# Decoder kernel: another order of the side work in the last cross attention (scores for maxima in the first ten key tiles, the next batch's operands over four groups)

## The chip, the cores and the metric

The kernel runs on one core of one Trainium2 chip. It is a decoder of twelve sublayers, written as one program in which every engine has its own list of instructions and waits on semaphores. The metric is the device time in microseconds of one execution. The engines are TensorE (PE), VectorE (DVE), ScalarE (ACT), GpSimd (POOL) and SyncE (SP, which here only issues DMAs).

## The reference, cut to what matters

The change touches the eleventh sublayer alone, the cross attention of layer 3. Its input is x (4 batches, 512 queries, 256 features) and a context of 1601 rows of 256 features for each batch.

```python
def _L3_xattn_ref(q, k, v, Wq, bq, Wk, bk, Wv, bv, Wo, bo):
    NUM_HEADS, HEAD_DIM = 16, 16
    qh = (q @ Wq + bq).reshape(B, Sq, NUM_HEADS, HEAD_DIM).transpose(0, 2, 1, 3)
    kh = (k @ Wk + bk).reshape(B, Sk, NUM_HEADS, HEAD_DIM).transpose(0, 2, 1, 3)
    vh = (v @ Wv + bv).reshape(B, Sk, NUM_HEADS, HEAD_DIM).transpose(0, 2, 1, 3)
    scores = jnp.einsum('bhqd,bhkd->bhqk', qh, kh) * scale
    attn = jax.nn.softmax(scores, axis=-1)
    out = jnp.einsum('bhqk,bhkd->bhqd', attn, vh)
    return out.transpose(0, 2, 1, 3).reshape(B, Sq, QUERY_DIM) @ Wo + bo

x = _layernorm(x + _L3_xattn_ref(x, ctx_1024, ctx_1024, ...))
```

## The kernel before, in words

`l3_xattn` works through 16 groups: 4 batches of 4 quads p = 0 to 3, a quad being 4 of the 16 heads. Queries and keys are split into three bf16 parts, and a product of six pairs of parts is stacked on 96 rows of TensorE, so that bf16 matmuls give nearly f32 scores.

For a group g two things are done, in different groups' time:

- **Scores for maxima** (`scores`, matmul L3935, 32 entries a group: 4 heads x 4 query tiles x 2 halves of the keys). Each entry is two matmuls of 400 or 401 columns into two banks of PSUM, and one VectorE `reduce_max` over 800 or 802 columns (L4106). After the 32nd, `split_maxima` takes the negative maximum and splits it into three bf16 parts in five small VectorE operations (L4058 to L4066). The entry `negative` turns these by four matmuls (L3940), VectorE copies them to `below` (L4110), and three DMAs (L3839) write them as rows 96 to 98 of the group's queries.
- **Shifted scores, exponentials and values.** In the group's own time, 13 key tiles of 4 heads: `shifted` (matmul L3972, 512 columns, three banks in turn) gives the scores less the maximum, ScalarE takes `Exp` (L4032) into a ring of 8 tiles, and `values` (L3986, four f32 matmuls of 512 columns in four column groups of TensorE) adds a key tile's four heads into bank 7. The first `shifted` of a group waits for the DMAs of its `negative`.

The other entries are: `share` and `spread` (the reciprocals of the softmax sums of the group before, L3947, L3953, and the product into `oT`, L4117); `out` twice and `finish` for a batch that is done (L3959, L4122, layer norm; `finish` needs ScalarE's `Sqrt`, L4040, whose table is loaded before it and the one of `Exp` again after it); and the next batch's operands: `turn` x5 (transposes of x and the context, L3904, L3911), `parts` for two halves f of the features (`key` twice, L3920, `query`, L3923, with the stores of the three parts to DRAM), and `value` x7 (L3928).

All entries but `shifted`, `values`, the stores, `load` and `finish` are items: they use two slots of two banks in turn, so that TensorE may start an item only when VectorE has taken the last but one (`pe.wait_ge(item_taken, n - 2)`). For `key` and `query` ScalarE first writes the high part (L4024, L4021), VectorE then the rest (L4092, L4095), GpSimd the middle and low parts (L3859, L3861), and SP stores all three (L3818, L3824). `parts` has two buffers, so ScalarE waits before a piece for the store of the last but one.

The order of all of it is one list, made by `quad_plan(quads, kts)` at L1660, and every engine walks this list and does its own part of each entry. A group there is 14 x 4 = 56 places (13 key tiles and one more), numbered 0 to 55 below. At each of the first 52 stands a `shifted`, at each second place of a tile (5, 9, ... 53) the `values` of the tile before. Before the change the side entries (scores of the next group with `share` and `spread` among them, then the later ones) are spread evenly over all 56 places:

```python
        side = scores(g + 1) if g + 1 < G else []
...
        side += later
...
                upto = len(side) * (4 * kt + j + 1) // (4 * kts + 4)
                plan += side[done:upto]
```

There `later` holds, for quad 0, `out` and `finish` of the batch before, `turn` and the first half of `parts`; for quad 1 the second half of `parts`; for quad 2 `value`; for quad 3 nothing; and `negative` is put in at its third position, or at its end if it is shorter. At each group's start SP loads the operands of group g + 2 from DRAM (12 DMAs, L3835), after all stores so far.

Of the kernel before, what the change touches and what calls it, by code (L numbers as in the profile page):

```python
# [17 lines left out]
B, S, D = 4, 512, 256  # L18
# [1641 lines left out]
def quad_plan(quads, kts):  # L1660

    G = B * quads
    plan = []
    turn = lambda b: [("turn", b, i) for i in range(5)]
    key = lambda b, f: [("key", b, 2 * f), ("key", b, 2 * f + 1), ("query", b, f)]
    parts = lambda b, f: key(b, f) + [("store", b, 2 * f), ("store", b, 2 * f + 1), ("store_query", b, f)]
    value = lambda b: [("value", b, i) for i in range(7)]
    out = lambda b: [("out", b, 0), ("out", b, 1)]  # L1670
    scores = lambda g: [("scores", g, i) for i in range(4 * TT * 2)]
    plan += turn(0) + parts(0, 0) + parts(0, 1) + [("load", 0, 0), ("load", 1, 0), ("bias", 0, 0)]
    plan += value(0) + scores(0) + [("negative", 0, 0)]
    for g in range(G):
        b, p = divmod(g, quads)
        plan += [("load", g + 2, 0)] if g + 2 < G else []
        side = scores(g + 1) if g + 1 < G else []
        if g >= 1:
            side.insert(3, ("share", g - 1, 0))
            side.insert(6, ("spread", g - 1, 0))  # L1680
        later = []
        if p == 0 and b >= 1:
            later += out(b - 1) + [("finish", b - 1, 0)]
        if p == 0 and b + 1 < B:
            later += turn(b + 1) + parts(b + 1, 0)
        if p == 1 and b + 1 < B:
            later += parts(b + 1, 1)
        if p == 2 and b + 1 < B:
            later += value(b + 1)
        if g + 1 < G:  # L1690
            later.insert(min(2, len(later)), ("negative", g + 1, 0))
        side += later
        done = 0
        for kt in range(kts + 1):
            for j in range(4):
                if kt < kts:
                    plan.append(("shifted", g, 4 * kt + j))
                if j == 1 and kt >= 1:
                    plan.append(("values", g, kt - 1))
                upto = len(side) * (4 * kt + j + 1) // (4 * kts + 4)  # L1700
                plan += side[done:upto]
                done = upto
    plan += [("share", G - 1, 0), ("spread", G - 1, 0)] + out(B - 1) + [("finish", B - 1, 0)]
    return plan

# [135 lines left out]
def pair_plan(pairs, kts):  # L1841


    PAIRS = pairs
    G = B * PAIRS
    plan = []
# [1897 lines left out]
def l3_xattn(core, w, ctx_in):  # L3744
# [7 lines left out]
    LAST = kt_rows(M, KT - 1)  # L3752
    LOADS = 2 * len(STACK)
    plan = quad_plan(QUADS, KT)
    items, pieces = Counted(), Counted()
    for what, g, i in plan:
# [462 lines left out]
```

## Time and profile before

| what | value |
|---|---|
| median of 3 runs | 6393.2 us (6377.98 to 6394.25) |
| the profiled execution's own time | 6370.84 us |
| its span, first to last instruction | 6369.2 us |
| mean granted TensorE clock over the span | 0.848 |
| PE busy in the span | 4951.2 us (78%) |
| DVE busy in the span | 4013.2 us (63%) |
| ACT busy in the span | 3152.1 us (49%) |
| POOL busy in the span | 2594.5 us (41%) |

The profile is of one execution. Busy times are sums of instructions; a matmul's end is modelled, and matmuls overlap, so PE's busy share is no measure of how fast it works. The granted clock is 1.00 at 2.4 GHz and 0.50 at 1.2 GHz. Starts are in microseconds from the span's start. The sublayer that changes begins before 5246 us and its last group ends near 6202 us.

### The profile page before, as it was taken

What the parts mean: (1) busy time and instruction counts of PE and PEld (TensorE: products, weight loads), DVE (VectorE), ACT (ScalarE), POOL (GpSimd) and SP (SyncE); (2) the same over time, 40 slices, a digit from 0 to 9 for tenths busy, and PEclk for the clock granted to TensorE, in tenths of its full rate; (3) what the DMA queues carried; (4) which work ended last, traced back from release to release, by engine and by line L of the source; (5) the groups of instructions that cost most, each with busy time, mean ns of one, the idle gap of its engine ahead of it and who ended that gap; (6) DMA issues with size and microseconds to landing.
All of it is one profiled execution on the core that took longest, in us unless ns stands there. A gap on an engine that the chain in (4) does not pass through costs nothing. (4 is left out here: it accounts for less than half of the span.)

```text
span 6369.2 us, 88402 instructions
## 1 busy us (share of the span) xinstructions
PE 4951.2 (78%) x28856; PEld 2672.0 (42%) x28911; DVE 4013.2 (63%) x13714; ACT 3152.1 (49%) x4690; POOL 2594.5 (41%) x1354
## 2 busy tenths in 40 slices
PE   5888899999577677677677666669857758888987
PEld 3444433333234344444444444446644433333335
DVE  4564444444455699999999999732344456666641
ACT  2422122222133699899899888712112313555551
POOL 2001255455320689898888878620122031010000
PEclk8999999999788778687777667689978968999998
DMA  4400100000052111111011100030004414231200
GB/s 87 73 1 0 35 11 11 1 1 1 5 94 49 50 31 33 29 31 39 15 31 24 29 14 14 6 90 1 0 21 80 62 43 68 42 61 33 42 11 28
DMA packets 175866, 206.78 MB, mean 32 GB/s; under 512 B 49380, under 2 KB 156652, under 8 KB 172012
## 3 DMA queue, kind: packets, MB, share of 16 engines
q1 hardware_dynamic: 136548, 139.15, 9.7%
q10 hardware_dynamic: 38856, 61.95, 5.8%
q8 instruction: 231, 3.78, 0.3%
q14 instruction: 231, 1.89, 0.1%
HBM read 144.68 MB, written 55.49 MB: 31 GB/s over the span
## 5 line engine op out<-in xcount | busy, mean ns | idle before, releaser
L1283 DVE MAX8 l_candidates<-psum 128x8 f32<-128x95 f32 (+1 forms) x4352 | 888.7, 248 | 122.0 <-PE psum L1097 121.0
L1110 PE MATMUL psum<-ident,l_probs 128*128 128x128 f32 (+1 forms) x3328 | 659.6, 356 | 362.6 <-ACT l_probsT L1200 337.7
L1013 POOL TENSOR_TENSOR l_below<-l_exps,l_signs 128x1601 f32<-128x1601 f32 x256 | 801.2, 3130 | 303.6 <-ACT l_signs L1216 298.3
L1020 POOL TENSOR_TENSOR l_probs<-l_exps,l_kept_signs 128x1601 f32<-128x1601 f32 x256 | 801.7, 3132 | 1.9 <-ACT l_kept_signs L1223 1.9
L1110 PEld LDWEIGHTS psum<-ident,l_probs 128*128 128x128 f32 (+1 forms) x3328 | 508.5, 184 | 551.3 <-ACT l_probsT L1200 439.8
L4032 ACT ACTIVATE l_ring<-psum 128x512 f32<-128x512 f32 (+1 forms) x832 | 461.0, 597 | 367.4 <-PE psum L3972 366.2
L4106 DVE TENSOR_REDUCE l_maxima<-psum 128x2 f32<-128x800 f32 (+1 forms) x512 | 482.6, 987 | 141.8 <-PE psum L3935 138.1
L1967 POOL TENSOR_TENSOR l_sums<-l_sums,l_ring 128x1024 f32<-128x1024 f32 x192 | 451.0, 2349 | 284.9 <-ACT l_ring L2085 283.3
L1097 PE MATMUL psum<-l_ks,l_qs 96*128 96x512 bf16 (+1 forms) x1024 | 321.9, 456 | 266.7 <-ACT l_exps L1243 265.8
L2085 ACT ACTIVATE l_ring<-psum 128x1024 f32<-128x1024 f32 (+1 forms) x208 | 213.1, 1024 | 611.4 <-PE psum L2047 611.4
L1243 ACT ACTIVATE l_exps<-psum,l_negmax 128x1601 f32<-128x1601 f32 x256 | 408.6, 1596 | 147.1 <-DVE l_negmax L1275 145.5
L1292 DVE MAX8 l_next_best<-l_below 128x8 f32<-128x1608 f32 x256 | 467.8, 1827 | 9.9 <-POOL l_below L1013 9.4
L1200 ACT ACTIVATE l_probsT<-psum 128x1024 f32<-128x1024 f32 (+1 forms) x512 | 435.3, 850 | 6.9 <-PE psum L1110 6.9
L1216 ACT ACTIVATE l_signs<-l_exps,l_edge_exp 128x1601 bf16<-128x1601 f32 x256 | 418.9, 1636 | 8.3
L1223 ACT ACTIVATE l_kept_signs<-l_exps,l_bound 128x1601 bf16<-128x1601 f32 x256 | 415.0, 1621 | 1.4 <-POOL l_probs L1020 1.4
L2716 ACT ACTIVATE l_ring<-psum 128x512 f32<-128x512 f32 (+1 forms) x480 | 260.4, 570 | 294.3 <-PE psum L2655 262.2
L2147 DVE TENSOR_REDUCE l_maxima<-psum 128x2 f32<-128x802 f32 (+1 forms) x256 | 244.7, 987 | 227.8 <-PE psum L2013 226.0
L2771 DVE TENSOR_REDUCE l_maxima<-psum 128x4 f32<-128x1024 f32 (+4 forms) x260 | 268.2, 1056 | 167.4 <-PE psum L2608 163.4
L3935 PE MATMUL psum<-l_ks,l_qs 96*128 96x400 bf16 (+1 forms) x1024 | 287.0, 365 | 60.1 <-DVE l_whole L4095 25.2
L3972 PE MATMUL psum<-l_qs,l_ks 99*128 99x512 bf16 (+1 forms) x832 | 301.5, 403 | 31.9 <-DMA l_qs<-l_below 29.3
L1312 DVE MATCH_REPLACE8 l_candidates<-l_first,l_candidates 128x34 f32<-128x34 f32 (+4 forms) x1536 | 321.0, 209 | 0.3
L1097 PEld LDWEIGHTS psum<-l_ks,l_qs 96*128 96x128 bf16 x1024 | 98.6, 117 | 459.6 <-ACT l_exps L1243 226.6
(627 smaller groups left out, 9201.1 us busy)
## 6 DMA issues: line engine op xcount, KB each, us to landing
l_ks<-l_k_parts SPq DMA_DIRECT2D x384, 50.0 KB, 2.0
l_ks<-l_k_parts SPq DMA_DIRECT2D x96, 200.1 KB, 6.7
l_ks<-l_k_parts ACTq DMA_DIRECT2D x54, 256.0 KB, 9.1
l_ctx_rows<-ctx_dram SPq DMA_DIRECT2D x8, 1536.0 KB
l_k_parts<-l_parts SPq DMA_DIRECT2D x90, 128.0 KB
l_qs<-l_q_parts ACTq DMA_DIRECT2D x36, 256.0 KB, 14.7
l_v_kept<-l_v SPq DMA_DIRECT2D x4, 1872.0 KB, 6.4
l_k_parts<-l_parts SPq DMA_DIRECT2D x24, 300.0 KB, 3.9
```

What stands on the lines that cost most here:

```text
L1013: pool.tensor_tensor(best.below[:, 0:M], best.exps[:, n % EXPS], bufs.signs[:], ALU.mult).then_inc(below_ready, 1)
L1020: pool.tensor_tensor(best.probs[:, n % 2], best.exps[:, n % EXPS], bufs.kept_signs[:], ALU.mult).then_inc(probs_ready, 1)
L1097: last = t_.matmul(core.psum[:, chunk(c)], best.qs[0:ROWS, g % 2, q * P:(q + 1) * P], best.ks[0:ROWS, g % 2, chunk(c)], start=True, stop=True)
L1110: last = t_.transpose(core.psum[0:r, 4 * BANK + j * P:4 * BANK + (j + 1) * P], best.probs[:, n % 2, (kt + j) * P:(kt + j) * P + r], core.i ...
L1200: nc.scalar.activation(best.probsT[:, n % SLOTS, kt:kt + count], core.psum[:, 4 * BANK:4 * BANK + count * P].rearrange("p (k n) -> p k n", ...
L1216: nc.scalar.activation(bufs.signs[:], best.exps[:, n % EXPS], ACT.Sign, scale=-1.0 - 2.0 ** -20, bias=bufs.edge_exp[:, n % 2:n % 2 + 1], a ...
L1223: nc.scalar.activation(bufs.kept_signs[:], best.exps[:, n % EXPS], ACT.Sign, bias=bufs.bound[:, n % 2:n % 2 + 1], accum_out=best.wrong[:, ...
L1283: vec.max(bufs.candidates[:, n % 2, i * BEST:(i + 1) * BEST], core.psum[:, c:c + w]).then_inc(segment_step, 1)
L1292: vec.max(bufs.next_best[:], best.below[:]).then_inc(below_taken, 1)
L1967: pool.tensor_tensor(sums[0:r, g % 2], sums[0:r, g % 2], ring[0:r, e % RING], ALU.add).then_inc(summed, 1)
L4032: nc.scalar.activation(ring[0:r, e % RING], core.bank(4 + e % 3)[0:r], ACT.Exp, scale=SCALE).then_inc(exp_ready, 1)
L4106: last = vec.reduce_max(maxima[:, g % 2, q, h, half], bank[:, :, 0:widths[half]], AX.X)
```

## The change

`quad_plan` sets the places itself. `EARLY = 3`: the 32 scores are spread over places 0 to 39, which are the first ten key tiles (four places of every five have one), and `negative` stands at place 40. `share` and `spread` stay at places 3 and 6. `out` x2 and `finish` stand at places 10, 14 and 18 of quad 0. The next batch's operands are spread over places 24 to 55 of all four groups: `turn` in quad 0 (24, 30, 36, 43, 49), the first half of `parts` in quad 1 and the second in quad 2 (`key` at 24 and 29, its store at 34, `query` at 40, behind `negative`; the stores of the second key and of the query at 45 and 50), and `value` in quad 3 (24, 28, 33, 37, 42, 46, 51). No other line of the kernel changes.

```diff
+    EARLY = 3
...
-    key = lambda b, f: [("key", b, 2 * f), ("key", b, 2 * f + 1), ("query", b, f)]
-    parts = lambda b, f: key(b, f) + [("store", b, 2 * f), ("store", b, 2 * f + 1), ("store_query", b, f)]
+    parts = lambda b, f: [("key", b, 2 * f), ("key", b, 2 * f + 1), ("store", b, 2 * f), ("query", b, f), ("store", b, 2 * f + 1), ("store_query", b, f)]
...
-        side = scores(g + 1) if g + 1 < G else []
+
+        places = 4 * (kts + 1)
+        at = [[] for _ in range(places)]
+
+        def spread(entries, first, end):
+            for i, entry in enumerate(entries):
+                at[first + i * (end - first) // len(entries)].append(entry)
+
         if g >= 1:
-            side.insert(3, ("share", g - 1, 0))
-            side.insert(6, ("spread", g - 1, 0))
-        later = []
+            at[3].append(("share", g - 1, 0))
+            at[6].append(("spread", g - 1, 0))
+        if g + 1 < G:
+            spread(scores(g + 1), 0, 4 * (kts - EARLY))
+            at[4 * (kts - EARLY)].append(("negative", g + 1, 0))
         if p == 0 and b >= 1:
-            later += out(b - 1) + [("finish", b - 1, 0)]
-        if p == 0 and b + 1 < B:
-            later += turn(b + 1) + parts(b + 1, 0)
-        if p == 1 and b + 1 < B:
-            later += parts(b + 1, 1)
-        if p == 2 and b + 1 < B:
-            later += value(b + 1)
-        if g + 1 < G:
-            later.insert(min(2, len(later)), ("negative", g + 1, 0))
-        side += later
-        done = 0
+            spread(out(b - 1) + [("finish", b - 1, 0)], 10, 22)
+        if b + 1 < B:
+            spread((turn, lambda b: parts(b, 0), lambda b: parts(b, 1), value)[p](b + 1), 24, places)
...
-                upto = len(side) * (4 * kt + j + 1) // (4 * kts + 4)
-                plan += side[done:upto]
-                done = upto
+                plan += at[4 * kt + j]
```

How this moves instructions shows best at three places.

TensorE at the end of a batch's last quad, before: the last scores stand among the last `shifted` matmuls (65 rows: the 13th key tile), and the `negative` (L3940) is the last thing ahead of the next group's first `shifted` matmuls.

```order
L3986 MATMUL psum<-l_1_ring,l_1_v 32x512 x4
L3935 MATMUL psum<-l_1_ks,l_1_qs 128x400 x2
L3972 MATMUL psum<-l_1_qs,l_1_ks 65x512 x2
L3935 MATMUL psum<-l_1_ks,l_1_qs 128x401 x2
L3935 MATMUL psum<-l_1_ks,l_1_qs 128x400 x2
L3986 MATMUL psum<-l_1_ring,l_1_v 32x512 x4
L3935 MATMUL psum<-l_1_ks,l_1_qs 128x401 x2
L3940 MATMUL psum<-ident,l_1_max_parts 12x128 x4
L3972 MATMUL psum<-l_1_qs,l_1_ks 128x512 x2
```

TensorE around the `negative` of the same group, in the change: it stands 12 `shifted` matmuls ahead of the group's end, and two of them are all that stands between the last scores and it. Two of the value items (L3928) stand around it in this quad.

```order
L3928 MATMUL psum<-l_1_wv,l_1_ctxT 128x256 x4
L3972 MATMUL psum<-l_1_qs,l_1_ks 128x512
L3935 MATMUL psum<-l_1_ks,l_1_qs 128x401 x2
L3972 MATMUL psum<-l_1_qs,l_1_ks 128x512 x2
L3940 MATMUL psum<-ident,l_1_max_parts 12x128 x4
L3972 MATMUL psum<-l_1_qs,l_1_ks 128x512
L3986 MATMUL psum<-l_1_ring,l_1_v 32x512 x4
L3972 MATMUL psum<-l_1_qs,l_1_ks 128x512
L3928 MATMUL psum<-l_1_wv,l_1_ctxT 128x256 x4
```

The five small operations of `split_maxima` thus have nothing but two `shifted` matmuls to hide behind, in every group; behind the `negative` come no scores any more.

VectorE in a quad 1, before: all scores' maxima, the split, and then two keys, the copy of `below` and the query in one run.

```order
L4106 TENSOR_REDUCE l_1_maxima<-psum 128x2 x27
L4058 TENSOR_REDUCE l_1_largest<-l_1_maxima 128x16
...
L4066 TENSOR_TENSOR l_1_max_parts<-l_1_rest,l_1_max_parts 128x4x4
L4092 SCALAR_TENSOR_TENSOR l_1_whole<-psum,l_1_bk,l_1_parts 128x800
L4092 SCALAR_TENSOR_TENSOR l_1_whole<-psum,l_1_bk,l_1_parts 128x802
L4110 CAST l_1_below<-psum 12x512
L4095 SCALAR_TENSOR_TENSOR l_1_whole<-psum,l_1_bq,l_1_parts 128x512
```

VectorE in the same quad, in the change: the keys stand among the maxima, four and eight of which come behind them, and the query stands behind `below`.

```order
L4106 TENSOR_REDUCE l_1_maxima<-psum 128x2 x15
L4092 SCALAR_TENSOR_TENSOR l_1_whole<-psum,l_1_bk,l_1_parts 128x800
L4106 TENSOR_REDUCE l_1_maxima<-psum 128x2 x4
L4092 SCALAR_TENSOR_TENSOR l_1_whole<-psum,l_1_bk,l_1_parts 128x802
L4106 TENSOR_REDUCE l_1_maxima<-psum 128x2 x8
L4058 TENSOR_REDUCE l_1_largest<-l_1_maxima 128x16
...
L4110 CAST l_1_below<-psum 12x512
L4095 SCALAR_TENSOR_TENSOR l_1_whole<-psum,l_1_bq,l_1_parts 128x512
```

The two keys are no longer next to each other, and the query comes 16 places behind the first of them instead of two or three.

## Rows read from the trace of the kernel before

**Rows 1.** Windows from first `values` to first `values`: batches 0, 1, 2, groups 12-14, group 13.
```profile
core 0: us, PE busy (x) PEld busy (x) DVE busy (x) ACT busy (x) POOL busy (x), PEclk, DMA share, GB/s
5315.91:5544.79 228.88, 205.61 (x1079) 80.37 (x1078) 146.68 (x182) 122.87 (x219) 15.97 (x16) 0.92 0.30 52
5544.79:5781.49 236.70, 210.29 (x1119) 84.81 (x1118) 152.07 (x200) 125.58 (x221) 15.97 (x16) 0.93 0.28 49
5781.49:6014.84 233.35, 207.57 (x1111) 82.84 (x1110) 151.00 (x198) 125.36 (x221) 15.97 (x16) 0.94 0.25 42
6014.84:6170.31 155.47, 135.76 (x747) 50.05 (x746) 102.45 (x138) 90.11 (x162) 2.76 (x4) 0.90 0.13 17
...
6073.47:6122.24 48.77, 41.97 (x241) 14.56 (x240) 33.44 (x42) 29.26 (x53) 0.00 (x0) 0.92 0.17 21
```

**Rows 2.** Timeline, group 6, a tile with three scores: start, us, engine, line [idle before].
```profile
5701.50 1.06 PE L3986 MATMUL psum<-l_ring,l_v 128*32 128x512 f32 x8
5702.50 0.51 PE L3935 MATMUL psum<-l_ks,l_qs 96*128 96x400 bf16 x2
...
5703.05 2.79 DVE L4106 TENSOR_REDUCE l_maxima<-psum 128x2 f32<-128x800 f32 x3 [0.69 <-PE psum L3935]
...
5704.10 0.52 PE L3935 MATMUL psum<-l_ks,l_qs 96*128 96x400 bf16 x2 [0.30 <-DVE l_maxima L4106]
...
5704.45 0.59 PE L3972 MATMUL psum<-l_qs,l_ks 99*128 99x512 bf16 x2
...
5704.98 1.06 PE L3986 MATMUL psum<-l_ring,l_v 128*32 128x512 f32 x8
```

**Rows 3.** Timeline of TensorE, group 15, tiles without scores.
```profile
6170.31 1.94 PE L3986 MATMUL psum<-l_ring,l_v 128*32 128x512 f32 x8
...
6173.74 1.06 PE L3986 MATMUL psum<-l_ring,l_v 128*32 128x512 f32 x8
...
6176.31 1.07 PE L3986 MATMUL psum<-l_ring,l_v 128*32 128x512 f32 x8
```

**Rows 4.** Timeline of TensorE from group 7's last scores to group 8's first shifted.
```profile
5768.08 0.52 PE L3935 MATMUL psum<-l_ks,l_qs 96*128 96x401 bf16 x2
...
5771.00 0.58 PE L3940 MATMUL psum<-ident,l_max_parts 128*12 128x128 bf16 x4 [2.40 <-DVEq L4068]
...
5775.30 1.03 PE L3972 MATMUL psum<-l_qs,l_ks 99*128 99x512 bf16 x2 [3.71 <-DMA l_qs<-l_below]
```

**Rows 5.** Windows of TensorE: us, PE busy, granted clock, DMA share, GB/s.
```profile
5770.00:5786.00 16.00, 11.29 (x41) 0.50 0.72 95
5769.00:5770.00 1.00, 0.00 (x0) 0.69 0.00 0
1817.00:1818.00 1.00, 0.00 (x0) 1.00 1.60 205
```

**Rows 6.** Timeline, group 4: a key (TensorE, the matmul behind it, VectorE), a query (ScalarE).
```profile
5598.85 2.92 PE L3920 MATMUL psum<-l_ctxT,l_wk 128*128 128x400 f32 x8 [0.26 <-DVE l_ctxT L4088]
...
5601.61 0.38 PE L3972 MATMUL psum<-l_qs,l_ks 99*65 99x512 bf16 x1
...
5602.77 1.05 DVE L4092 SCALAR_TENSOR_TENSOR l_whole<-psum,l_bk,l_parts 128x800 f32<-128x800 f32 x1 [4.07 <-ACT l_parts L4024]
...
5611.02 0.69 ACT L4021 ACTIVATE l_parts<-psum,l_bq 128x512 bf16<-128x512 f32 x1 [5.37 <-DMA l_k_parts<-l_parts]
```

**Rows 7.** Timeline, group 4: an output tile (TensorE, last VectorE step) and ScalarE's table loads.
```profile
5579.82 3.72 PE L3959 MATMUL psum<-l_wo,l_oT 128*128 128x256 f32 x16 [0.30 <-DVE l_maxima L4106]
...
5585.38 0.17 DVE L4141 TENSOR_SCALAR spread<-moments 128x2 f32<-128x2 f32 x1
...
5590.13 1.28 ACT L4040 ACT_TABLE_LOAD   x1
...
5592.94 1.58 ACT L4032 ACTIVATE l_ring<-psum 128x512 f32<-128x512 f32 x3
```

**Rows 8.** Timeline of TensorE, group 6: a value item and the matmul behind it.
```profile
5713.51 1.89 PE L3928 MATMUL psum<-l_wv,l_ctxT 128*128 128x256 f32 x8
...
5715.24 0.38 PE L3972 MATMUL psum<-l_qs,l_ks 99*128 99x512 bf16 x1
```

## The prediction

> **What bounds the kernel now.** I read the granted clock and the span first, then windows cut at each group's first `values`, then the timeline inside a few tiles. The windows [rows 1] say what each part of the sublayer takes (228.9, 236.7 and 233.4 us for batches 0 to 2, 155.5 for groups 12 to 14), and that VectorE and ScalarE do not bound it: in group 13, which has no operands to make, they are busy 33.4 and 29.3 of 48.8 us. The timeline of a tile [rows 2] shows what does: TensorE works through the list in order and meets VectorE at the two slots. At full clock a score takes TensorE 0.35 us (5704.10 to 5704.45), a `shifted` 0.21, a `values` 1.00 and 0.1 before it; VectorE begins 0.55 after a score's first matmul and needs 0.93 for each (2.79 for three); a score may begin 1.04 after VectorE began the last but one. Walking the list with these six numbers gives 3.48 for this tile, which is what stands there (5701.50 to 5704.98), so I use the walk for the new order too. A tile without scores takes 2.56 [rows 3]: there TensorE and ScalarE wait for each other. At a group's end without cover TensorE waits 2.40 for the split maxima and 3.71 for the DMAs of `below` [rows 4], and the granted clock falls from 1.00 to 0.50 in that gap and stays there for 16 us and more [rows 5].
>
> **The change part by part.**
>
> *A bare group* (no operands). By the walk, the change's pattern of four scores in five places repeats after 20 places, 16 scores, in 17.65 us: 3.53 a tile. The parts of a group are: last `values` to first `values` with six `shifted`, four scores and `share`, 5.55; the eight tiles to place 37, 28.6; `spread` among them, 1.0; the tile with the `negative`, 5.5; three tiles without scores, 7.7. Sum 48.3 us, against 48.8 in group 13 [rows 1]. So what the early `negative` gives (no wait for `below`, no low clock at the group's start) is paid back by scores packed denser and by three tiles in which ScalarE is the partner and nothing else moves.
>
> *The negative is a wait of its own now.* The last score's VectorE work begins 0.91 behind its matmul, and the `negative` can begin 2.37 after that (2.92 less 0.55 in [rows 4]). TensorE has two `shifted` to do in those 3.28 us, so it stands still for about 2.5 us, 2.3 as the profile will write it. Behind it on TensorE are `shifted` and `values`, so ScalarE runs dry too. This happens in all 15 groups that have a `negative`; before, quads 0, 1 and 2 hid it under outputs, keys or values. It is in the 5.5 above.
>
> *Keys and queries* (quads 1 and 2). A key holds TensorE for 2.76 us, and its slot for 5.0 (5598.85 to 5603.82, [rows 6]); less than the first it cannot cost, nor more than the second. With scores behind it the walk gives 3.8. A query behind the `negative` costs its own 1.8. A quad has 2 x 3.8 + 1.8 = 9.4. Removed is ScalarE's wait for the first key's store (5.37 us, [rows 6]): the query now comes 16 places, over 14 us, behind that key, and the store needs less than that. The stores meet nothing on SP but the `negative`'s three DMAs, and the next `load` waits for them at the start of quads 2 and 3; its data is needed a group later, 48 us. POOL's two operations for each piece are moved with it and have no one waiting.
>
> *Values* (quad 3). One holds TensorE for 1.73 (5713.51 to 5715.24, [rows 8]). Four among scores cost 7.6 by the walk; two in tiles without scores 1.1 each (0.6 of such a tile is TensorE's idle time); the half one nothing. 9.8 in all. Bounds: 6.6 if that idle time swallows 0.6 for each of six, 10.8 if none.
>
> *Turns* (quad 0). Eight transposes of 128 columns against a value's eight of 256 make half of 1.73, 0.87. Three among scores, two behind: 4.0. Bounds 1.5 and 5.
>
> *Outputs and finish* (quad 0 of batches 1 to 3). An output holds TensorE for 3.55 (its 3.72 less the 0.17 by which a modelled end runs over) and VectorE until 5.73 after its start [rows 7]; the walk gives 8.3 for two. The finish has ScalarE load two tables, 2.8 us from 5590.13 to 5592.94 [rows 7], now with scores behind it: 2.9. Together 11.2.
>
> *Sum.* A batch with outputs: 4 x 48.3 + 11.2 + 4.0 + 18.8 + 9.8 = 237; batch 0: 226 (no outputs, and one `spread` less); groups 12 to 14: 3 x 48.3 + 11.2, less 2.1 for a last boundary without scores, 154. Against [rows 1]: -3, 0, +4 and -2. The order alone makes **-1 us**; the moves cancel.
>
> *The clock.* Of the five ends with a gap of 2.40 us at full clock, four had the clock fall inside it, as in [rows 4, 5]; elsewhere it held at 1.00 through a gap of 2.30, of which one microsecond is shown [rows 5]. The new gap lies between. I take 12 falls in 15. One costs what group 15 shows [rows 3]: a tile of 3.43 (6170.31 to 6173.74) for one of 2.56, and 0.3 ahead of it, 1.2; 1.5 where a query or a value stands there as well. 12 x 1.5 = **+18**. Bounds: 0 if it never falls, and the second rival's price.
>
> The Trainium skill, page "TensorE: Matmul & The Clock Gate", section "A second HAM failure mode: psum-queue depth-cycling", says that TensorE standing still briefly and often between groups of matmuls, as it cycles through PSUM's banks, makes its clock swing and costs throughput. For the tiles with scores the trace does not agree: each has such waits, and its `values` takes 1.06 [rows 2], not the 1.94 of the low clock [rows 3]. By the rule the sum would be that of the second rival, by the rows it is +17.
>
> Total -1 + 18 = +17 us, on the profiled execution 6371 to 6388. That execution was 22 us below the median of the three runs, so I put the same difference on the median: 6393 + 17 = 6410. That is 0.27%; a measurement of this kernel can tell about 0.3% (19 us) from no change.
>
> **Rivals.**
>
> *The clock holds* (20%): 2.3 us is as little as the gap that did nothing [rows 5]. Then -1 us, no change. Against it: the four of five.
>
> *The clock stays low, slower* (16%). In [rows 5] it was low for 16 us, 11.3 of them at work, although TensorE was never idle there once it had restarted. If each `negative` starts such a stretch, it covers 3.3 tiles without scores, at 0.87 each 2.9 us, and a query (1.9) or two values (3.5) in most quads, 1.5 on average: 4.4 x 15 = 66, in sum +65 us, 6458. It decides from the point where a fall costs more than 1.3 us in every group. This is also what the section named above would give.
>
> *The operands hide, faster* (13%). TensorE's own work in a score tile is 3.1 of 3.53 us. If outputs, keys, turns and values filled the 0.44 idle in four tiles of each of 12 quads, 21 us of the above would vanish, and with the clock held the change makes -22 us, 6371. For it: those waits exist. Against it: TensorE keeps the order of the list, and the walk shows that a long item makes the two slots wait longer, not shorter.
>
> *The long items block, slower* (9%). If each of 12 keys costs its whole chain (5.0) and each of 6 outputs 5.7, the sum grows by 14 + 9 = 23, to +40 us, 6433.
>
> **How the numbers follow.** My forecast, +17, has 42%; its own spread (falls from 8 to 15, at 1.0 to 2.0 us each, is +7 to +29) puts 30 of them within 0.3% and 12 above. Faster: 0.13. Same: 0.20 + 0.30 = 0.50. Slower: 0.12 + 0.16 + 0.09 = 0.37. The range reaches from -20 (it takes in the clock that holds, the lower bounds of values and turns, and half of the third rival) to +50 (all of the last rival), and leaves out most of the second: 6373 to 6443.
>
> **What would show each step.** Windows from first to first `values`: some 48 us in groups 13 and 14, near 58 in quads 1 to 3, near 63 in quad 0. The `negative` (L3940) with an idle time of 2.1 to 2.5 us before it in all 15 groups, released by VectorE's split; no wait for `l_qs<-l_below` at any group's start but the first; no wait of L4021 for `l_k_parts`. The granted clock at 0.50 right behind most negatives for 4 to 8 us, and at 1.00 at group starts. Tiles of 2.56 where no scores stand, and 17.6 for five tiles with sixteen. Batches far under 230 us would say that the walk overcounts the long items; a stretch of low clock of over 10 us behind the negatives, or over 245 us for a batch, that the second rival holds.

## The result, and the profile after

The changed kernel takes 6408.7 us (median of eight) where the kernel before takes 6377.0 (median of eight, three of them those of the table ahead): a ratio of 1.004, with a 95% interval of 1.0028 to 1.0052, or 18 to 33 us more. (One disturbed run of 13284.66 us is left out of the ratio; the two medians alone would make it 1.005.) The forecast was +17 us with a range of -20 to +50. The unaltered change was run once more beside the last experiments and gave 1.0033 (1.002 to 1.0045). So it is slower, by slightly more than the 0.3% that can be told from no change.

| what | before | after |
|---|---|---|
| span of the profiled execution | 6369.2 us | 6407.2 us |
| mean granted clock over the span | 0.848 | 0.852 |
| first `values` of group 0 | 5315.91 | 5326.40 |
| the stage: first `values` of group 0 to the last of group 15 | 886.2 us | 915.4 us |
| stretches of low clock in the stage | 12, together 133 us | 21, together 72 us |

The two spans differ by 38 us, of which only 29 arise in the stage that was changed. Some 10 are there before it begins (and 2 fewer behind it), in code that is the same in both: the second profile of the same changed kernel reaches its first `values` at 5315.25, as before did. So they are scatter, and I read the stage alone. (The number of low stretches and their length are summed from windows of 1 us each.)

Windows of the kernel after, cut at the same places as [rows 1]: batches 0, 1 and 2, groups 12 to 14, and group 13.

```profile
core 0: us, PE busy (x) PEld busy (x) DVE busy (x) ACT busy (x) POOL busy (x), PEclk, DMA share, GB/s
5326.40:5559.54 233.14, 204.61 (x1080) 74.79 (x1079) 144.77 (x182) 122.40 (x219) 15.96 (x16) 0.96 0.28 50
5559.54:5805.37 245.83, 214.46 (x1119) 82.12 (x1118) 151.22 (x201) 125.47 (x222) 15.96 (x16) 0.96 0.26 47
5805.37:6049.77 244.40, 212.96 (x1119) 81.82 (x1119) 151.22 (x201) 125.47 (x222) 15.94 (x16) 0.97 0.24 41
6049.77:6210.37 160.60, 138.27 (x745) 47.69 (x744) 100.19 (x138) 90.93 (x163) 2.78 (x4) 0.95 0.12 16
6112.92:6162.16 49.24, 43.03 (x241) 13.64 (x240) 32.75 (x43) 29.34 (x54) 0.00 (x0) 0.97 0.16 18
```

Against [rows 1] these are +4.3, +9.1, +11.0 and +5.1 us, and +0.5 for group 13. The clock is higher in every window and the time is longer all the same: the order costs time that the clock does not show, or the clock's falls, though shorter, hit it harder. The timeline of TensorE in group 6 shows where: the last score and the two `shifted` behind it, the `negative`, the query.

```profile
5724.87 0.51 PE L3935 MATMUL psum<-l_ks,l_qs 96*128 96x401 bf16 x2
5725.22 0.60 PE L3972 MATMUL psum<-l_qs,l_ks 99*128 99x512 bf16 x2
5728.11 0.38 PE L3940 MATMUL psum<-ident,l_max_parts 128*12 128x128 bf16 x4 [2.30 <-DVEq L4068]
5728.42 3.26 PE L3923 MATMUL psum<-xT,l_wq 128*128 128x512 f32 x4
...
5732.04 1.21 PE L3986 MATMUL psum<-l_ring,l_v 128*32 128x512 f32 x8
...
5734.75 1.06 PE L3986 MATMUL psum<-l_ring,l_v 128*32 128x512 f32 x8
...
5737.32 1.07 PE L3986 MATMUL psum<-l_ring,l_v 128*32 128x512 f32 x8
```

TensorE stands still for 2.30 us until VectorE's split is done; then the query runs at half speed (3.26 us). Windows of 1 us around it show the granted clock:

```profile
core 0: us, PE busy (x), PEclk, DMA share, GB/s
5726.00:5727.00 1.00, 0.00 (x0) 1.00 0.00 0
5727.00:5728.00 1.00, 0.00 (x0) 1.00 0.00 0
5728.00:5729.00 1.00, 0.89 (x6) 0.99 0.00 0
5729.00:5730.00 1.00, 1.00 (x3) 0.50 0.00 0
5730.00:5731.00 1.00, 1.00 (x2) 0.50 0.01 4
5731.00:5732.00 1.00, 1.00 (x2) 0.50 0.03 8
5732.00:5733.00 1.00, 1.00 (x9) 0.80 0.92 297
```

Here the clock falls after TensorE has started again, and is back at 1.00 after 3.4 us. The wait stands in all 15 groups (1.99 to 2.30 us), the fall in 13 of them, between 0.2 us before the wait's end and 1.5 us behind it. The forecast had said this much. It had not said what stands at the end of five groups. Here is TensorE's timeline at the start of group 6:

```profile
5679.05 1.06 PE L3986 MATMUL psum<-l_ring,l_v 65*32 65x512 f32 x8 [0.95 <-ACT l_ring L4032]
...
5682.22 0.38 PE L3972 MATMUL psum<-l_qs,l_ks 99*128 99x512 bf16 x1
5682.76 1.05 PE L3947 MATMUL psum<-l_sum_rows,l_held 128*128 128x4 f32 x8 [0.16 <-DVE l_maxima L4106]
5683.67 0.50 PE L3935 MATMUL psum<-l_ks,l_qs 96*128 96x401 bf16 x2
5684.01 0.59 PE L3972 MATMUL psum<-l_qs,l_ks 99*128 99x512 bf16 x2
5684.54 1.92 PE L3986 MATMUL psum<-l_ring,l_v 128*32 128x512 f32 x8
```

and the windows of 1 us at the same place (us, PE busy, granted clock, DMA share, GB/s):

```profile
5683.00:5684.00 1.00, 1.00 (x10) 1.00 1.07 141
5684.00:5685.00 1.00, 1.00 (x8) 0.80 1.01 119
5685.00:5686.00 1.00, 1.00 (x8) 0.50 1.12 135
```

The longest wait in the 8 us ahead is the 0.95 of the last tile without scores, then come 0.30 and 0.16, and TensorE is busy through the windows; yet the clock falls within the one that begins at 5684. Of the 21 falls 13 stand at a `negative`, 5 at a group's end like this one, and 3 behind `finish`, where TensorE waits for ScalarE's tables (its timeline in group 4):

```profile
5585.31 1.69 PE L3986 MATMUL psum<-l_ring,l_v 128*32 128x512 f32 x8 [2.32 <-ACT l_ring L4032]
```

The waits of the stage from 5300 to 6230 say that the other two things went as intended (what waited, us in total, times, longest):

```profile
engine line waited for: us in total, times, longest us
ACT l_ring L4032 <- PE psum L3972: 395.8, 378, 56.1
...
PE psum L3940 <- DVEq L4068: 35.8, 16, 2.3
...
ACT l_parts L4021 <- PE psum L3923: 31.1, 6, 5.4
```

The two waits that went, in the same view of the kernel before:

```profile
ACT l_parts L4021 <- DMA l_k_parts<-l_parts: 38.9, 6, 8.0
...
PE psum L3972 <- DMA l_qs<-l_below: 29.3, 10, 5.3
```

`L4021` now waits for its own matmul (31.1 us in six), no longer for the first key's store. TensorE waits for `below` once, ahead of group 0 (3.74 us), where before it waited ten times. What came in is the PE row of L3940, 35.8 us, of which 33.5 are in the 15 groups.

### The profile page after: what moved, and what is told of

It reads as the page before. It is cut to its first block and busy times, and to the rows that moved or that the text cites. A ratio compares the mean times of both kernels' runs of the same rounds, so it can differ in the third digit from the quotient of the medians.

```text
span 6407.2 us, 88402 instructions
## 1 busy us (share of the span) xinstructions
PE 4967.4 (78%) x28856; PEld 2664.5 (42%) x28911; DVE 4010.8 (63%) x13714; ACT 3149.1 (49%) x4690; POOL 2592.8 (40%) x1354
## 5 line engine op out<-in xcount | busy, mean ns | idle before, releaser
L3859 POOL CAST l_parts<-l_whole 128x800 bf16<-128x800 f32 (+2 forms) x24 | 18.5, 770 | 682.9 <-DVE l_whole L4092 476.1
```

## The experiments

Theory A: what costs is that nothing covers the `negative`: the wait of about 2.3 us itself, and the fall of the clock behind it. Its rivals: that the operands among the scores cost it (long items block the two slots), or the denser scores themselves. The kernel before stood beside each group of runs: 6362.6 us beside the first four, 6361.1 beside the next four, 6373.0 beside the last four. All ratios are to it.

**The negative one tile later (neg44).**

```diff
-            at[4 * (kts - EARLY)].append(("negative", g + 1, 0))
+            at[4 * (kts - EARLY) + 4].append(("negative", g + 1, 0))
```

> The change, with the negative at place 44 instead of 40 and nothing else moved. Theory A (the uncovered negative is what the change lost by): the idle time of some 2.3 us before each negative goes, and with it the 13 clock falls that begin there; 15 x 2.5 us and about 15 us of clock, so some 45 to 55 us less than the change, ratio to the kernel before 0.995 to 0.998; bare groups of 45 to 46 us instead of 48 to 49. Theory B (scores packed into ten tiles and long items among them are the loss, the negative is only where it shows): 10 us less at most, ratio 1.002 to 1.004.

Measured: 0.9942 (0.9928 to 0.9956), 6331.1 us. Group 6, and group 13 (bare), in windows:

```profile
5656.69:5711.74 55.05, 49.54 (x262) 16.99 (x261) 35.43 (x46) 31.66 (x57) 6.61 (x6) 1.00 0.32 60
6059.52:6105.30 45.78, 41.68 (x242) 13.53 (x241) 32.76 (x43) 29.24 (x54) 0.00 (x0) 1.00 0.16 20
```

and the timeline of TensorE at the `negative` of group 6:

```profile
5699.78 0.59 PE L3972 MATMUL psum<-l_qs,l_ks 99*128 99x512 bf16 x2
5700.31 0.39 PE L3940 MATMUL psum<-ident,l_max_parts 128*12 128x128 bf16 x4
```

The same instructions in nearly the same order, and the wait is gone from all 15 groups, with the clock at 1.00 behind each. The stage is 862.4 us, 53 less than in the first profile of the change. This one edit turns the loss into a gain, as theory A said, and the ratio is a little lower than it had put it. The profile still has nine low stretches of 3.4 us: three behind `finish` and six at a group's end, like those of the change. One of these slows the first `values` of group 7:

```profile
5711.74 1.87 PE L3986 MATMUL psum<-l_ring,l_v 128*32 128x512 f32 x8
```

**The scores alone (scores_alone).** Scores and `negative` as in the change; outputs, `finish` and the next batch's operands in their old quads, all of them spread over places 40 to 55, so that outputs and `finish` move too.

```diff
-            spread((turn, lambda b: parts(b, 0), lambda b: parts(b, 1), value)[p](b + 1), 24, places)
+        if p == 0 and b >= 1:
+            later += out(b - 1) + [("finish", b - 1, 0)]
+        if p == 0 and b + 1 < B:
+            later += turn(b + 1) + parts(b + 1, 0)
...
+            spread(later, 40, places)
```

> One half of the change alone: scores in places 0 to 39 and the negative at 40, but outputs, turns, keys and values in the quads where the kernel before had them, spread over places 40 to 55. Theory A: groups 13 and 14 as in the change (48 to 49 us), the negatives stand bare in every group, and the queries wait for the first key's store again (5 us of idle time of ScalarE), so no faster than the kernel before, 5 to 20 us slower, ratio 1.001 to 1.003. Theory B: no long item stands among scores, so the loss goes, ratio 0.995 to 1.000.

Measured: 1.0013 (1.0003 to 1.0023), stage 892.2 us. Its quad 3 of batch 1 is a bare group in which the clock did not fall:

```profile
5734.60:5782.85 48.25, 41.69 (x242) 13.54 (x241) 32.76 (x43) 29.35 (x54) 0.00 (x0) 1.00 0.23 31
```

The walk had given 48.3 for it. All 15 `negative` wait 2.22 to 2.30 us here too, so there is a loss even without the moved operands. It is smaller than the change's, 0.13% for 0.33 to 0.40%.

**The operands alone (operands_alone).** Operands as in the change, scores even over all 56 places, `negative` at the end.

```diff
-            spread(scores(g + 1), 0, 4 * (kts - EARLY))
-            at[4 * (kts - EARLY)].append(("negative", g + 1, 0))
+            spread(scores(g + 1), 0, places)
+            at[places - 1].append(("negative", g + 1, 0))
```

> The other half alone: operands, outputs and finish at the change's places, but scores spread evenly over all 56 places and the negative at the group's last place. Theory A: every group now ends with 2.4 us of idle time for the split, 3.7 for the three DMAs and a clock fall, which only a batch's last quad had before; some 48.5 us for a bare group, so within 10 us of the change on either side, ratio 1.002 to 1.006. Theory B: looser scores among the operands give back 20 us or more against the change, ratio up to 1.001.

Measured: 1.0096 (1.0081 to 1.0111), stage 945.2 us, dearer than theory A had it. TensorE's timeline at a group's end: both waits of [rows 4] now stand uncovered:

```profile
5792.63 0.38 PE L3940 MATMUL psum<-ident,l_max_parts 128*12 128x128 bf16 x4 [2.40 <-DVEq L4068]
5796.73 0.61 PE L3972 MATMUL psum<-l_qs,l_ks 99*128 99x512 bf16 x1 [3.71 <-DMA l_qs<-l_below]
```

and the clock is low for 10 to 14 us behind most of them, 208 us in the stage. With no long item between the last scores and it, the end of a group is the worst of the places tried for the `negative`; half of the change is worse than the whole.

**Only one tile early (early1_neg52).** `EARLY = 1`, `negative` at place 52.

```diff
-    EARLY = 3
+    EARLY = 1
...
-            at[4 * (kts - EARLY)].append(("negative", g + 1, 0))
+            at[4 * (kts - EARLY) + 4].append(("negative", g + 1, 0))
```

> Scores over twelve tiles (places 0 to 47, 2.7 a tile) and the negative at place 52, the rest as in the change. Theory A: the split is covered by a tile and a half, only a part of the DMAs' 3.7 us is left at the group's start, and the tiles are cheaper than at 3.2 scores; a bare group of 42 to 45 us, ratio 0.985 to 0.993. Theory B: packing matters, the negative's place doesn't: ratio about 0.998.

Measured: 1.0059 (1.0046 to 1.0072); no theory had it so. The split is covered, but the DMAs of `below` are not: TensorE waits 2.1 to 2.9 us for them at a group's start, and 7.2 us at the end of two of the quads 0, where two context loads stand ahead on SP (in the third, with none ahead, 2.14 us). TensorE's timeline at the first of these:

```profile
5594.33 0.38 PE L3940 MATMUL psum<-ident,l_max_parts 128*12 128x128 bf16 x4
5595.23 1.07 PE L3986 MATMUL psum<-l_ring,l_v 65*32 65x512 f32 x8 [0.51 <-ACT l_ring L4032]
5603.55 0.61 PE L3972 MATMUL psum<-l_qs,l_ks 99*128 99x512 bf16 x1 [7.26 <-DMA l_qs<-l_below]
```

The clock is low for 168 us. An early `negative` needs two covers, its split's and its DMAs'.

**The clock held through the wait (fill_gap).** The change, and 12 matmuls of 400 columns before the `negative`'s wait, into the second bank of its slot, which the `negative` does not use and nobody reads; so the output is unchanged and the split takes as long, but TensorE works through the wait.

```diff
+                        if g >= 1:
+                            for _ in range(12):
+                                t_.matmul(bank[:, 1, 0:400], qs[0:ROWS, g % SLOTS, 0, 0:P], ks[0:ROWS, g % SLOTS, 0, 0:400], start=True, stop=True)
```

> The change, with twelve matmuls of 400 columns into an unread bank issued on TensorE just ahead of each negative's wait (from the second negative on), so that TensorE works through the wait and the wait stays as long. Their output is read by nobody; the kernel's result is not altered. What it gives is the price of the clock falls at the negatives alone. Theory A1 (the stall itself is the larger part): bare groups of 48.3 us, 12 to 20 us less than the change, ratio 1.001 to 1.002. Theory A2 (the clock is the larger part of the 60 us between the change and the negative at place 44): 35 us less or more, ratio 0.998 or below. If the clock falls all the same, the fill is no longer than the gap and 1.004 stays.

Measured: 1.0019 (1.001 to 1.0029), stage 894.7 us, no fall at any `negative`. TensorE's timeline at the `negative` of group 6 (the added lines shift those behind them by three):

```profile
5701.23 2.20 PE L3940 MATMUL psum<-l_ks,l_qs 96*128 96x400 bf16 x12
5703.36 0.39 PE L3943 MATMUL psum<-ident,l_max_parts 128*12 128x128 bf16 x4
```

The window of group 13, bare, at full clock:

```profile
6077.44:6125.61 48.17, 43.82 (x254) 14.59 (x253) 32.76 (x43) 29.34 (x54) 0.00 (x0) 1.00 0.12 17
```

This parts theory A in two. The stage is 7 us shorter than in the second profile of the change (902.0 us, falls at 10 negatives) and 21 shorter than in the first (915.4, 13 falls there and 5 at group ends); by the ratios, of two sessions, it is 9 to 13 us. The 7 is a lower bound for the falls at the `negative`, as this kernel has six low stretches of its own elsewhere (three of 3.4 us and three of 6.8). Group by group a fall at the `negative` costs 1.1 to 1.8 us (quad 1 takes 57.51 us here, 59.21 and 59.27 there; group 13 takes 48.17 here, 49.24 in the first profile), which makes some 15 to 20 us for 10 to 13 falls, an estimate. The wait alone is what remains between this kernel and neg44, as both have 30.7 us of low clock in the stage: 894.7 - 862.4 = 32 us. It is the larger part.

**The negative half a tile later (neg42).**

```diff
-            at[4 * (kts - EARLY)].append(("negative", g + 1, 0))
+            at[4 * (kts - EARLY) + 2].append(("negative", g + 1, 0))
```

> The negative at place 42: two more shifted matmuls and one values (1.5 us of TensorE's work) between the last scores and it. Theory A: the idle time of 2.3 us before it shrinks to 0.8 to 1.0 and the clock does not fall there, bare groups near 46.8 us, ratio 0.995 to 0.998, between the change and place 44 but nearer to the latter. A theory by which any wait there brings the clock down expects falls at most negatives still, and 1.000 or above.

Measured: 0.9973 (0.9963 to 0.9982), stage 862.6 us; the wait ahead of a `negative` is 0 to 0.44 us. By the trace two places are as good as four; the ratio is 0.3% above neg44's, taken in another session.

**Two tiles early (early2_neg48).** `EARLY = 2`, scores over 44 places, `negative` at place 48.

```diff
-    EARLY = 3
+    EARLY = 2
...
-            at[4 * (kts - EARLY)].append(("negative", g + 1, 0))
+            at[4 * (kts - EARLY) + 4].append(("negative", g + 1, 0))
```

> Scores over eleven tiles (2.9 a tile) and the negative at 48. In the run with twelve tiles and place 52 TensorE waited 2.3 us for the DMAs of below at each group's start and the clock was low for 10 us behind it. From place 48 the 4.3 us from the negative to its data fit into two tiles, so I expect no such wait, bare groups of 44.5 to 45.5 us and a ratio of 0.990 to 0.995. If the wait for the DMAs appears (over 0.5 us), 0.998 or more.

Measured: 0.9944 (0.993 to 0.9958), 6325.4 us, and the shortest stage, 846.0 us. By the ratio it is no better than neg44 (0.9942, another session); the 16 us are seen in the stage alone. The window of group 13, bare:

```profile
6037.02:6081.13 44.11, 40.99 (x242) 13.69 (x241) 32.85 (x43) 29.11 (x54) 0.00 (x0) 1.00 0.17 22
```

The same work as in neg44's 45.78, with a score tile more and a tile without scores less. No wait for `below` but the first, and one of 1.39 us for the split in each quad 1.

**The scores alone, with the later negative (scores_alone_neg44).** As scores_alone, with the `negative` at place 44.

```diff
-            at[4 * (kts - EARLY)].append(("negative", g + 1, 0))
+            at[4 * (kts - EARLY) + 4].append(("negative", g + 1, 0))
```

> Early scores and the negative at 44, operands, outputs and turns in their old quads behind place 40. In the run of the scores' half alone a batch took 235.6 us, of which operands and outputs were 42.6 us, against 49.1 us where they stand among the scores (the negative at 44). If keys and values among scores are what makes that difference, this one has bare groups of 45.8 us and batches of 226 to 229, 10 to 20 us less than with the change's places, ratio 0.990 to 0.993. If the queries' wait for stores and its clock falls outweigh that, 0.995 or more.

Measured: 0.999 (0.998 to 1.0), stage 877.8 us. With the later `negative` in both, the spread of operands and outputs is worth 0.5% (0.9942 against 0.999, two sessions) and 15 us of the stage; with the uncovered one it cost 0.2% (1.0033 against 1.0013, two sessions) and 10 us. The two parts of the change do not add: spread operands pay only where the `negative` is covered. The forecast of 10 to 20 us less than neg44 missed. The later `negative` helps the old quads less, as is seen in quad 1, 60.7 us where scores_alone had 58.1: there the query waits 4.5 to 5.0 us for the first key's store, where it waited 0.7 to 0.8.

**The change again (after_again).** Nothing edited, beside the next three.

> The change itself, unaltered, timed beside the three below on one chip, so that they can be compared without the differences between chips. As before: ratio 1.003 to 1.005, 13 or so clock falls at the negatives.

Measured: 1.0033 (1.002 to 1.0045), stage 902.0 us with 13 falls (10 at negatives, 3 at `finish`). Two windows of group 6, with the same instructions; the first profile:

```profile
5684.56:5745.40 60.84, 52.70 (x265) 17.88 (x264) 35.41 (x46) 31.66 (x57) 6.61 (x6) 0.94 0.29 56
```

and this one:

```profile
5670.09:5729.12 59.03, 51.05 (x262) 17.62 (x261) 35.44 (x46) 31.66 (x57) 6.60 (x6) 0.97 0.31 57
```

The first has the fall at its start that was shown above, the second has not: 1.8 us. Neg44's 55.05, with no fall and no wait, is the third point of this line.

**Finish in the tiles without scores (neg44_finish46, early2_neg48_finish46).** Both with `finish` at place 46 in place of 18.

```diff
-            spread(out(b - 1) + [("finish", b - 1, 0)], 10, 22)
+            spread(out(b - 1), 10, 18)
+            at[46].append(("finish", b - 1, 0))
```

> The negative at 44 and the finish at place 46 instead of 18, behind all scores. If the finish among scores is what made quad 0 of batches 1 to 3 dearer than the sum said (63.9 us where 61.1 were worked out), the wait of values for ScalarE of 2.3 us at place 21 and the clock fall behind it go, and quad 0 takes 61 to 62 us: 6 to 9 us less than neg44, ratio 0.992 to 0.993. If ScalarE's table loads cost the same among tiles without scores, nothing changes: 0.994.

> Scores over eleven tiles, the negative at 48 and the finish at 46: the candidate for the fastest. In the traces the eleven tiles took 16 us less than the ten with the negative at 44; with the finish moved the two gains should add: ratio 0.989 to 0.992, 5 to 10 us under neg44_finish46. If it is no faster than neg44_finish46, the tiles' gain is lost to falls of the clock.

Measured: 0.9975 (0.9965 to 0.9985), stage 878.2 us, and 0.995 (0.9937 to 0.9963), stage 857.2. Both stages are longer, by 16 and 11 us, than without the edit, and both expectations missed. By the ratios the first is slower than neg44 (0.9942); the second cannot be told from early2_neg48 (0.9944). Timeline of the first, ScalarE and TensorE, at batch 0's `finish` (lines are one higher than in the change):

```profile
5587.56 1.28 ACT L4041 ACT_TABLE_LOAD   x1
...
5589.07 1.28 ACT L4033 ACT_TABLE_LOAD   x1
...
5590.37 1.56 ACT L4033 ACTIVATE l_ring<-psum 128x512 f32<-128x512 f32 x3
...
5591.02 1.93 PE L3987 MATMUL psum<-l_ring,l_v 128*32 128x512 f32 x8 [3.02 <-ACT l_ring L4033]
```

Where there are no scores, TensorE has nothing to do but wait for ScalarE: 3.02 us for 2.32, and the low clock lasts 14 to 17 us for 3.4. By the stages, two table loads are cheaper among scores than beside them.

**The values in the last four tiles (neg44_values_late).**

```diff
-            spread((turn, lambda b: parts(b, 0), lambda b: parts(b, 1), value)[p](b + 1), 24, places)
+            spread((turn, lambda b: parts(b, 0), lambda b: parts(b, 1), value)[p](b + 1), 40 if p == 3 else 24, places)
```

> The negative at 44 and the seven value items at places 40 to 55 of quad 3 instead of 24 to 55, where no scores stand. If values among scores are the dearer, quad 3 takes 55 to 57 us instead of 58.2, 4 to 9 us less in all than neg44, ratio 0.993 to 0.994; if they cost 1.7 us of TensorE wherever they stand, quad 3 stays at 58 and the ratio at 0.994 to 0.995.

Measured: 0.9949 (0.9936 to 0.9962), stage 860.1 us; quad 3 has 55.9, 57.5 and 57.5 us for 58.2. The 55.9 has no fall of the clock at its start, where the others and all three of neg44 have one, so like with like the trace gives 0.7 us a batch; the ratio gives nothing.

## Why the prediction came out as it did

**The size.** +17 us forecast; +25.5 by the ratio (0.40% of 6377.0), 21 by the second one. The range held it. That the median came out at 6408.7 where 6410 was forecast is luck: with more runs the kernel before came down from 6393 to 6377, and the change cost more than forecast. The likeliest verdict, within 0.3% (0.50), was missed by 0.1%; slower by more had been given 0.37.

**The order's own sum, -1 us: held, as far as it can be worked out.** Three profiles of this order, the third with its waits filled, have 21 falls and 915.4 us, 13 and 902.0, and 6 (fill_gap) and 894.7. By the number of falls (8 for 13.4 us, 7 for 7.3) the six that are left take 6 to 10 us, and without any fall this order would need 885 to 888. By their length (71.6, 44.4 and 30.7 us of low clock, some half a microsecond lost per microsecond of it) it would need 880. Both are estimates, not runs; before had 886.2 and the forecast was 885. By groups in fill_gap: bare 48.17 (48.3 forecast), quads 1 and 2 without a fall 57.51 (57.7), quad 3 58.6 (58.1; so the values cost 10.4, not 9.8), quad 0 64.2 with one fall (63.5). One slip is in the sum: batch 0, without outputs and one `spread`, is 237 - 11.2 - 1.0 = 225, not 226, which makes -2. That -1 is no plain "nothing happens": the waits for `below` and for the first key's store did go, and 15 waits of 2.2 us on average took their place. Neg44 shows both sides, 45.78 for a bare group where before had 48.77 [rows 1] and the change 49.24.

**"12 falls in 15", 1.5 us each, +18: nearly right.** 13 and 10 in the two profiles. Each low stretch is 3.4 us, not the 4 to 8 named; its price is 1.1 us in group 13 (49.24 - 48.17), 1.5 in group 3 (60.08 in the first profile, 58.60 without the fall in the second), 1.8 in group 1 (59.27 against fill_gap's 57.51).

**The step that failed: "at 1.00 at group starts".** The sum had falls at the negatives and nowhere else. Eight more stand in the first profile: 3 behind `finish` (all three in the second as well, forecast only as a wait of 2.9 us of [rows 7]) and 5 at group ends. At 1.4 us each (20.7 us for the 15 falls between the first profile and fill_gap) they are 11 us, and -1 + 13 x 1.5 + 11 = +29.5, the stage's +29. This sum is made afterwards and rests on the count of falls; by their length all falls together are 35 us of 915.4 and 22 of 902.0, where +18 was forecast. Neg44 shows the same: no fall at a `negative`, and nine elsewhere. Whoever counts the places where the clock may fall has to count those too where TensorE hardly waits.

I had set aside, for tiles with scores, the rule of the Trainium skill, page "TensorE: Matmul & The Clock Gate", section "A second HAM failure mode: psum-queue depth-cycling", that frequent brief idling between groups of matmuls makes the clock swing. The `values` of 1.92 us at 5684.54, in a tile with scores and with no wait over 0.95 us in the 8 us ahead of it, speaks against my having done so. So do three falls in the midst of tiles with scores, two in fill_gap and one in neg42, behind a wait of 1.33 us for a key's slot (at 5453.02 in fill_gap). The rule fits them, though no run here isolates bank cycling as the cause. As a second rival (+65 us) it stays refuted: the stretches are 3.4 us, and 72 us in all is less than the 133 before.

**The rivals.** The clock that holds (-1): refuted by 13 of 15. The long items that block (+40): refuted for keys by 57.51 against the walk's 57.7, and seen in no quad. The operands that hide (-22): refuted by the same 57.51.

**The other signs.** No wait for `below` but the first, none of L4021 for the store, 2.56 us for tiles without scores (5734.75 to 5737.32 is 2.57): as forecast. Open: why the clock fell at five group ends in one execution of the change, at none in the next, and at six in neg44; and why neg42 and neg44, with equal stages, differ by 0.3% in ratio. No run was made that would settle either.

## What to carry to other kernels

A small serial step moved out of a cover needs a new one: price the wait at its new place and look whether a few entries later it would cost nothing, since here one line (the `negative` four places later) turned +0.4% into -0.6% against the kernel before, about 1% in all. When a change of order moves the time little, walk the bare unit once with and once without each wait; a sum of -1 us can be a gain of 3 us a group that is paid back by a wait in the same group. Put a stop of the partner engine (here two table loads) where the first engine has other work, not where the list looks empty; the stages of two kernels say so, and the ratio of one.

## What the runs showed of the hardware that was not expected

- The granted clock fell for 3.4 us at group ends without an idle time of over 0.95 us in the 8 us ahead (5 times in one execution of the change, not once in the other, 6 times in neg44), and one such fall cost 1.8 us (group 6, 60.84 and 59.03).
- Behind waits of 2.0 to 2.3 us it fell in 13 of 15 groups of one execution, 10 of 15 of the next and 6 of 15 in scores_alone, and held in the others with the same wait (2.30 ahead of 6198.21 is one of them).
- The low stretches differ in length: 3.4 us behind every `negative` of the change and behind its `finish`, 6.8 to 17 us around the waits for `below` at group ends (before, operands_alone, early1_neg52), 14 to 17 us behind `finish` where there are no scores.
- The stage of one and the same program differed by 13 us between two profiles, with 21 falls in one and 13 in the other.
